# Second attention: score products on 64 rows of TensorE, issued for two heads at a time

## The edit

`kz` keeps the keys once. A head's scores contract only its own 64 partitions of `QS` and `kz`, rows 0 to 63 or 64 to 127. From the fifth unit on the scores of units u and u + 1, two heads of one sequence, are issued together after one wait: the 128-wide products of both, then the 256-wide ones, each head into its own bank, with one signal for both at the end. GpSimd no longer clears `kz`, and copies the keys in one piece instead of two.

```diff
--- before.py
+++ after.py
@@ -101,7 +101,7 @@
 
             with ExitStack() as above:
                 return [above.enter_context(nc.sbuf_tensor(name, shape, f32r)) for name, shape in shapes]
-        kz_t, = first_columns(("kz", [P, 2, TOK]))
+        kz_t, = first_columns(("kz", [P, TOK]))
         EXP = sb("EXP", [P, E * FX])
         QS_t, tail_t, wtail_t = first_columns(("QS", [P, 2, TOK]), ("q_tail", [P, 2, TOK]), ("w_tail", [P, 4 * P]))
         R2 = sb("R2", [P, 5 * DK * NB * T1])
@@ -160,7 +160,7 @@
         QS = QS_t[:, :, :]
 
 
-        kz = kz_t[:, :, :]
+        kz = kz_t[:, :]
         probT8 = [RB[:, 6144 + k * WIDE:6144 + (k + 1) * WIDE] for k in range(8)]
         ysum = RD[:, 2048:3072]
         scr4 = [RD[:, 3072 + k * WIDE:3072 + (k + 1) * WIDE] for k in range(4)]
@@ -229,6 +229,15 @@
             nc.tensor.matmul(bank[:, P:WIDE], c.q_of(odd, j, 2 * b + 1), c.k_of(j, b, S), start=True, stop=True)\
                 .then_inc(c.s_S, 1)
 
+        def pe_two_scores(pe, c, u):
+
+            pe.wait_ge(c.s_mx, u + 2 - c.depth)
+            for lo, hi in ((0, P), (P, WIDE)):
+                for v in (u, u + 1):
+                    (j, b), bank = c.place(v % c.U), ps[:, c.banks[v % c.depth], :]
+                    last = nc.tensor.matmul(bank[:, lo:hi], c.q_of(0, j, 2 * b + lo // P), c.k_of(j, b, hi - lo), start=True, stop=True)
+            last.then_inc(c.s_S, 2)
+
         def pe_turn(pe, c, u, l, bank_free):
             pe.wait_ge(c.s_ready, u + 1)
             bank_free()
@@ -284,8 +293,9 @@
         by_step = lambda v: lambda l, q: v[:, l % 8 // 4, 2 * (l % 4) + q:2 * (l % 4) + q + 1]
         mla = Core("mla", 2, lambda l: (l % 2, l // 2), lambda odd, j, t: qh[odd][j][:, t * P:(t + 1) * P],
                    lambda j, b, w: (kT, kTB)[j][:, b * S:b * S + w], by_step(mx), lambda l: probT4[l % 4], (0, 1), scr, prob, "s_scaled")
-        gat = Core("gat", 4, lambda l: (l % 4, l // 4), lambda odd, j, t: QS[:, j // 2, t * P:(t + 1) * P],
-                   lambda j, b, w: kz[:, j % 2, b * S:b * S + w], by_step(mx), lambda l: probT8[l % 8], (0, 1, 6), scr4, prob4)
+        half_rows = lambda j: slice(QROWS * (j % 2), QROWS * (j % 2 + 1))
+        gat = Core("gat", 4, lambda l: (l % 4, l // 4), lambda odd, j, t: QS[half_rows(j), j // 2, t * P:(t + 1) * P],
+                   lambda j, b, w: kz[half_rows(j), b * S:b * S + w], by_step(mx), lambda l: probT8[l % 8], (0, 1, 6), scr4, prob4)
 
         QB = (5, 6)
         AB = (7, 4)
@@ -917,13 +927,6 @@
             stage(2)
             nc.gpsimd.memset(no_keys, 0.0).then_inc(sem("s_kz"), 1)
             pool.wait_ge(sem("s_kz"), 1)
-            nc.gpsimd.tensor_copy(kz, no_keys.unsqueeze(1).broadcast_to([P, 2, TOK])).then_inc(sem("s_kz"), 1)
-
-            def keys_in(j):
-                r = slice(QROWS * j, QROWS * (j + 1))
-                nc.gpsimd.tensor_copy(kz[r, j, :], kshT[r, :]).then_inc(sem("s_kz"), 1)
-                pool.wait_ge(sem("s_kz"), j + 3)
-
             def heads_in(i, b, at):
                 v = slice(b * S, (b + 1) * S)
                 for w in range(2):
@@ -947,10 +950,11 @@
                         pool.wait_ge(mla.s_S, UNITS - mla.U)
                         pool.wait_ge(sem("s_spread"), 16 * 2 * NH)
                     first_heads(u - UNITS + 5)
-                if u in (19, 27):
+                if u == 19:
                     pool.wait_ge(sem("s_scaled"), u + 1)
                     pool.wait_ge(sem("s_xbank_read"), 2)
-                    keys_in((u - 19) // 8)
+                    nc.gpsimd.tensor_copy(kz, kshT).then_inc(sem("s_kz"), 1)
+                    pool.wait_ge(sem("s_kz"), 2)
             with pool.Fori(1, 4) as i:
                 for b in range(NB):
                     pool.wait_ge(gat.s_S, 16 * i + 4 * b - 12)
@@ -1116,7 +1120,7 @@
                     copy_abs(i + 1, 1, 1)
                 if 7 <= u < UNITS + 2 and u % 2 == 1:
                     if u == 7 + NB * (NP - 1):
-                        act.wait_ge(sem("s_kz"), 4)
+                        act.wait_ge(sem("s_kz"), 2)
                     copy_out((u - 7) // 2)
                 if l in (5, 6) and i + 2 < NP:
                     copy_raw(i + 2, l - 5, False)
@@ -1458,7 +1462,8 @@
                     if not first or l >= OVER:
                         if l % 4 == 0:
                             pe.wait_ge(sem("s_slot"), 4 * i + l // 4 + 1)
-                        pe_scores(pe, gat, i, l, first)
+                        if l % 2 == 0:
+                            pe_two_scores(pe, gat, u)
                     if not (first and l < 3):
                         pe_turn(pe, gat, u - 3, l - 3, lambda: pe.wait_ge(mla.s_pt, UNITS + l - 4) if first and l < 5 else turned_read(i, l - 5))
                     if first and l == 8:
```

## The computation

```python
gating = jax.nn.softmax(x @ W_gate.T, axis=-1)
indicator = jax.nn.one_hot(jnp.argmax(gating, axis=-1), H)
q, k, v = jnp.split(x @ W_qkv.T, 3, axis=-1)
k_shared = jnp.einsum('bth,bthd->btd', indicator, k)
v_shared = jnp.einsum('bth,bthd->btd', indicator * top1_val, v)
att = jnp.einsum('bhqd,bkd->bhqk', q, k_shared) / math.sqrt(hd)
att = softmax(where(causal, att, -inf))
y = jnp.einsum('bhqk,bkd->bhqd', att, v_shared)
```

## Baseline

| | before |
|---|---|
| time, median of 3 (lowest to highest) | 469.4 us (468.19 to 470.74) |
| the profiled execution: time, span | 467.56 us, 465.4 us |
| TensorE, VectorE, ScalarE, GpSimd busy over the span | 440.0, 313.4, 265.3, 195.6 us |
| chain of waits, share of TensorE | 80% |
| score products of the second attention, first and last start | 197.2 us, 271.3 us |

### One profiled run, no edit

One profiled execution on the slowest core, in us unless ns is written; L12 is line 12 of the kernel. 1 busy time (PEld: TensorE's weight loads), 2 busy tenths in 40 slices (PEclk: granted clock), 3 DMA queues, 4 the chain that ended last, 5 costly groups with the idle time before them and its releaser, 6 DMA issues.

```text
span 465.4 us, 8153 instructions
## 1 busy us (share of the span) xinstructions
PE 440.0 (95%) x2408; PEld 297.3 (64%) x2408; DVE 313.4 (67%) x1051; ACT 265.3 (57%) x677; POOL 195.6 (42%) x275
## 2 busy tenths in 40 slices
PE   3999998999999999999999999997999999999992
PEld 2766556666766766768777878643665566666652
DVE  6199678776777778788998858574554356225666
ACT  2544627576676667788787753369832176453122
POOL 2068439678787767731111001057301582132210
PEclk9999999999999999999999999989899999999998
DMA  8891270747846110010000007899100111100032
GB/s 263 215 282 38 47 214 12 104 81 86 118 73 82 42 45 1 2 46 2 2 2 1 1 1 272 316 389 355 35 23 13 38 44 45 52 29 24 23 113 92
DMA packets 35786, 42.17 MB, mean 91 GB/s; under 512 B 10176, under 2 KB 29760, under 8 KB 35232
## 3 DMA queue, kind: packets, MB, share of 16 engines
q1 hardware_dynamic: 34496, 38.58, 32.0%
q0 software_dynamic: 1104, 3.02, 1.8%
q10 hardware_dynamic: 144, 0.07, 0.1%
HBM read 27.22 MB, written 6.04 MB: 71 GB/s over the span
## 4 chain that ended last, share of the span: by engine, by line
PE 80%; DVE 8%; issue 3%; DMA 3%; ACT 3%; POOL 3%; SPq 0%; DVEq 0%; ACTq 0%
PE ps L1616 15%; PE ps L1630 9%; PE ps L236 7%; PE ps L1506 6%; PE ps L229 6%; PE ps L1273 6%; PE ps L228 4%; PE ps L1345 4%; PE ps L1396 4%; PE ps L1309 3%; PE ps L1530 3%; PE ps L1286 2%; PE ps L1443 2%; ACT MB L280 2%; PE ps L1303 2%
## 5 line engine op out<-in xcount | busy, mean ns | idle before, releaser
L270 POOL TENSOR_SCALAR MB<-MB,ri 128x128 f32<-128x128 f32 (+1 forms) x128 | 69.7, 557 | 34.3 <-DVE ri L262 33.8
L280 ACT ACTIVATE MB<-MB,mx 128x128 f32<-128x128 f32 (+1 forms) x128 | 57.1, 447 | 45.9 <-DVE mx L247 45.8
L280 ACT ACTIVATE R<-R,mx 128x128 f32<-128x128 f32 (+1 forms) x128 | 50.6, 446 | 12.2 <-DVE mx L247 11.9
L247 DVE CUSTOM_DVE_ANT_0 MB<-ps,tables 128x128 f32<-128x128 f32 (+1 forms) x128 | 40.3, 352 | 23.5 <-PE ps L229 23.3
L1616 PE MATMUL ps<-EXP,rope_feat 128*128 x120 | 54.1, 594 | 0.0
L733 DVE TENSOR_TENSOR MB<-MB,ps 128x512 f32<-128x512 f32 x23 | 15.8, 686 | 53.4 <-ACT MB L1250 25.0
L1250 ACT ACTIVATE MB<-ps 128x512 f32<-128x512 f32 x23 | 13.7, 597 | 61.2 <-PE ps L1616 61.1
L247 DVE CUSTOM_DVE_ANT_0 R<-ps,tables 128x128 f32<-128x128 f32 (+1 forms) x128 | 40.3, 354 | 7.8 <-PE ps L229 7.5
L256 DVE COPY EXP<-ps 128x384 f32<-128x384 f32 x80 | 43.7, 547 | 1.8 <-PE ps L236 1.8
L1616 PEld LDWEIGHTS ps<-EXP,rope_feat 128*128 128x128 f32 x120 | 22.5, 190 | 23.8 <-issue 23.4
L1015 POOL DMA_INDIRECT token_rows<-MB,row_i x15 | 16.6, 1107 | 49.8 <-DVE MB L752 49.2
(11 more groups left out here) (253 smaller groups left out, 1022.7 us busy)
## 6 DMA issues: line engine op xcount, KB each, us to landing
EXP<-in_w_gu SPq DMA_DIRECT2D x8, 1024.0 KB, 13.3
R<-R SPq DMA_DIRECT2D x64, 64.0 KB, 2.0
EXP<-in_w_dn SPq DMA_DIRECT2D x8, 512.0 KB, 13.0
EXP<-in_w_nope SPq DMA_DIRECT2D x1, 2048.0 KB, 11.4
EXP<-in_w_o SPq DMA_DIRECT2D x1, 2048.0 KB, 12.6
EXP<-xn SPq DMA_DIRECT2D x16, 128.0 KB, 4.6
EXP<-EXP SPq DMA_DIRECT2D x16, 128.0 KB, 4.9
MB<-sorted_rows SPq DMA_DIRECT2D x15, 128.5 KB, 2.0
```

The costliest lines, as they stand in the source:

```text
L247: last = nc.vector.tensor_tensor_reduce(out=c.scr[l % c.scr_depth][:, lo:hi], in0=ps[:, c.banks[u % c.depth], lo:hi], in1=mask[:, lo:hi], ...
L270: last = nc.gpsimd.tensor_scalar(v[:, lo:hi], v[:, lo:hi], ri[:, at, k + q:k + q + 1], 1.0, ALU.mult, ALU.mult)
L280: last = nc.scalar.activation(c.prob[l % c.prob_depth][:, lo:hi], c.scr[l % c.scr_depth][:, lo:hi], ACT.Exp, bias=c.least(l, q), scale=-1. ...
```

## A guess before measuring

TensorE was taken to pace the second attention, VectorE capping the gain at 7.5 us. Some 15 groups at about 0.25 us (0.46 us saved less two changes at 0.1 us) give 3.5 us; forecast 466.0 us, range 461.5 to 471.0.

## Timing with the edit

Run time stayed within half a per cent, up by 0.39%.

The changed kernel takes 471.47 us (469.93 to 472.2) against 469.2 us before, both medians of eleven executions: ratio 1.0039, 95% interval 1.0024 to 1.0054. The ratio is of the means; by it the kernel is slower by about 1.8 us (1.1 to 2.5). The forecast was 466.0 us, faster.

The account below looks back on a forecast made before the run.

Parts of the forecast that it names:

- 3.5 us less from pairing heads on half rows: Second attention: a group of four units loses about 0.25 us, and some 15 groups give 3.5 us.
- TensorE paces this part: Second attention, 206 to 254 us: TensorE busy throughout a round of 18.40 us, VectorE for 16.42 us of it.
- row halves run side by side: Score products: two heads on different row halves of the array run at once, assumed from column strips; no row showed it.
- the saving of 0.23 us per pair: Scores in TensorE's chain: a group of four units can lose two scores, 2 x 0.23 = 0.46 us.
- the emptying behind value products: Scores after value products take 0.20 us extra as the array empties; this should pass to the transposes that now follow.
- the price of the changes between half rows and the full array: Second attention: an estimated 0.1 us at each of two changes per group, taken off the 0.46 us saved.
- the rival: Every change to half rows empties the array, two more 0.20 us per pair: 5 us lost, 474.5 us; chance of slower 0.16.
- the sum: Per group 0.46 us saved less 0.1 us at each of two changes, about 0.25 us; 3.5 us over some 15 groups.
- its list of steps: TensorE's chain in the second attention: scores, three transposes, then value products or output projection.
- VectorE's cap of 2.0 us a round: Second attention: VectorE's busy time limits the gain to 2.0 us a round, 7.5 us over 3.75 rounds.
- fewer key copies on GpSimd: GpSimd's key copies lie off the path, so nothing was counted for having fewer of them.

## Afterwards

### Why the prediction was wrong

The main cause, stated outright: on half rows two heads do share the array, but every change between full and half rows empties it: the next weight load no longer runs under the products before it. In TensorE's chain of waits this cost 0.20 us on the way in and 0.15 us on the way out, 0.35 us per pair of heads against 0.23 us saved. With two heads still issued together but on full rows, the loss was gone (467.55 us against 468.94 us before in the same set, ratio 0.9976); with half rows and each head issued alone, every unit paid both and the kernel took 482.86 us.

- The prediction expected 3.5 us less from pairing heads on half rows. That TensorE paces this part held: it is busy for all of 18.40 us of a window from 216.60 us in both kernels, and its chain accounts for the change.
- That row halves run side by side held. One unit (one head and one sequence) alone on half rows cost 0.42 us in the chain, two together 0.43 us. Without the 0.20 us of entry that is 0.23 us, what one unit cost before, so the saving of 0.23 us per pair was right. In the timeline of the changed kernel the 128-wide products of both heads (L238) take 0.33 us, from one start; before, one such product alone (L228) took as long:

```profile
227.82 0.33 PE L238 MATMUL ps<-kz,QS 64*128 64x128 f32 x2
```

```profile
226.36 0.33 PE L228 MATMUL ps<-kz,QS 128*128 128x128 f32 x1
```

- That the emptying behind value products would pass from the scores to the transposes held too, at 0.15 us instead of 0.20 us.
- The step that failed is the price of the changes between half rows and the full array. The prediction took an estimated 0.1 us at each of two changes in a group of four units, 0.2 us. A group has two pairs and so four changes, and they measured 2 x (0.20 + 0.15) = 0.70 us: a pair costs 0.43 us where it would cost 0.23, and the transposes behind it 0.48 us instead of 0.33. Against 0.46 us saved by two pairs and the 0.05 us of the point above, that is 0.19 us lost in a group whose entries are both paid, where 0.25 us less were forecast. The 0.20 us itself had been read, but only behind the value products, which run on four strips of 32 columns; it was put into the rival and not into the sum.
- Only where a pair follows the value products directly is its entry free, since a unit's scores already paid 0.20 us there before. Such groups take 4.41 us, 4.43 before. In 8 groups a full-row step stands between, which the prediction did not look at (its list of steps has no transposes of finished heads): six with transposes of finished heads (4.81 us before, 5.00 after) and two with a projection (4.86 us before, 5.03 after). The 13 groups that both kernels make whole (8 of these and 5 of the others) sum to 6 x 0.19 + 2 x 0.17 - 5 x 0.02 = 1.38 us; they measured 1.33 us (60.73 us before, 62.06 after). From the last value products of the latent attention to the last ones of the second attention it is 1.32 us: the way to the first group takes 0.35 us more and the last, shorter group 0.37 us less, and these two cancel.
- With the finished heads' transposes and these projections moved ahead of the value products this stretch fell by 1.30 us, which is 6 x 0.15 + 2 x 0.20: what these steps had paid behind the strips (finished heads 0.59 instead of 0.44 us, the projection 0.63 instead of 0.43 us, as in the chain before):

```profile
250.48 0.35 PE ps L1446 x8
250.84 0.63 PE ps L1506 x2
...
252.02 0.43 PE ps L1506 x2
```

- The first four units, alone on half rows at the end of the latent attention, add 0.42 us. Together 1.74 us, against about 1.8 us measured (1.1 to 2.5).
- The rival, that every change to half rows empties the array, named the right mechanism at 474.5 us, which the range up to 471.0 us left out. It was too high because it priced every change at 0.20 us and in every group, and missed that part of the emptying was already being paid behind the value products.
- VectorE's cap of 2.0 us a round was never reached (a round took 18.48 us in the chain; the window of 18.40 us is a little short of one). That fewer key copies on GpSimd bring nothing held as far as the runs show: with GpSimd's work put back the kernel took 470.55 us, and the same 76.51 us from the last latent value products to the last of the second attention.

The Trainium skill says in "TensorEngine Tiling (Array Packing)", Key Properties, that a change of the tiling mode drains TensorE, and that tiles of one mode load and multiply in parallel. By that rule the pairs overlap and the steps around them do not; this case's trace agrees, with 0.33 us of idle ahead of the half rows' weight load, and 0.43 us for two heads against 0.42 us for one.

### What to carry to other kernels

Before cutting a product to part of the array, list what runs before and after it: here a visit to half rows cost two emptyings, one pair saved 0.23 us and paid 0.35 us, and the packed work between two changes has to save more than they cost. Group packed products, or set them next to others that empty the array anyway; such orderings are worth reading from the chain of waits, where an unhidden weight load shows as the first step that is longer than its equals.

### What the runs showed of the hardware

- Entering half rows cost 0.20 us and leaving them 0.15 us, at a granted clock of 1.00. It did not matter whether one head or two ran in between: one unit took 0.42 us of scores, a pair 0.43 us, and the transposes behind either took 0.48 us.
- Behind the column strips the price went with the step that followed: 0.15 us for transposes (0.59 us for those of finished heads, 0.44 us elsewhere), 0.20 us for scores (0.43 against 0.23 us) and 0.20 us for a projection (0.63 against 0.43 us). So the 0.20 us into half rows and the 0.15 us out of them may belong to the scores and the transposes rather than to the direction; no run separates the two.
- From one part shape straight to another (four column strips to two row halves) the pair cost the same 0.43 us as from full rows: the array empties once per change, not twice.
- Issuing the scores of two heads together on full rows was a gain by itself, ratio 0.9976 (0.9959 to 0.9993). In groups without finished heads the chain shows 4.38 us instead of 4.43 us. The half rows alone, against the same pairs on full rows, cost 2.04 us from the last latent value products to the last of the second attention (76.51 against 74.47 us).
